# Cross-attention over two modalities, eight cores: the second modality's value products in three passes on split operands

## The chip, the cores and the metric

One Trainium2 chip, all eight cores. Each core works on two of sixteen batches; the weights are the same on every core. The metric is the time of one execution on the device in microseconds, on the slowest core, median over runs. An engine's short names are those of the profile: PE is TensorE's matmuls, PEld its weight loads, DVE VectorE, ACT ScalarE, POOL GpSimd, SP the queue that issues the DMAs.

## What is computed

For each modality m (0: `ctx_512`, 1: `fside_BxSxS_0`; 256 rows of 256 columns a batch) the text x (256 rows of 512) attends to it, both are added to x, and a layer norm and a linear layer follow:

```python
def _cma(x1, x2, ln1_g, ln1_b, ln2_g, ln2_b, Wq, bq, Wk, bk, Wv, bv, Wo, bo):
    x1n = _ln(x1, ln1_g, ln1_b)
    x2n = _ln(x2, ln2_g, ln2_b)
    q = x1n @ Wq + bq
    k = x2n @ Wk + bk
    v = x2n @ Wv + bv
    attn = jax.nn.softmax(jnp.einsum('bqe,bke->bqk', q, k) * scale, axis=-1)
    ctx = jnp.einsum('bqk,bke->bqe', attn, v)
    return ctx @ Wo + bo
out_a = _cma(text, audio, ...)
out_v = _cma(text, video, ...)
output = out_a + out_v + text
residual = output
output = _ln(output, ln_g, ln_b) @ fc_W + fc_b
return output + residual
```

## The kernel before

The weights are joined first. Wk with Wq gives `M` (512 x 256 for each modality, `joined_weights`, from the loaded tiles `qk0`, `qk1`), and Wv with Wo gives `WA` (256 x 512 for each modality, `output_weights`, from `vo0`, `vo1`). Each `vo` tile holds four slices e of 128 rows: 258 columns of Wv and bias, then 512 columns of Wo. One product `output_weights(i)` is one half (128 rows) of a WA: four matmuls of 128 x 128 by 128 x 512, one for each e. There are four such products, in the order `WA_ORDER` = 0, 2, 1, 3, so i = 0 and 2 belong to modality 0, and i = 1 and 3 to modality 1. All four are done on plain float32.

Other products are done on split operands: ACT writes a high part of type fp32r (`hi_...`), DVE or POOL the difference to it as a low part (`lo_...`), and PE makes three passes (high by high, high by low, low by high; `passes`). That is so for `project` (M by the turned x), `output` (context by WA) and `linear` (turned y by fc).

The stages, in PE's order: join the weights of modality 0 and 1 (`joined_weights`), with the turns of x (`turn_z1`) and of the contexts (`turn_z2`) and the projections t (`project_batch`, `project`) between them; the row terms of the scores (`row_terms`, `row_term_columns`); the scores (`scores(k)`, k = 2 m + batch), the products of `output_weights`, the turned probabilities (`turn_probs`), the contexts (`context`); the constant rows of the output and of the linear layer (`constant_row`); `output(n)` for the four tiles of 128 rows; and for each tile `turn_y` and `linear`, and the result stored.

Every engine runs a list of calls, written out by hand at the end of its block, strictly in order, and waits for semaphores at each. There is no scheduler. What stands behind a waiting call on an engine waits too. Calls that matter here:

- DVE: `output_row(m, e)` (line 794) adds a slice's bias products to `c_row`; `lo_M`, `norm_ctx`, `row_max`, `exp_biases`, `invert`, `lo_WA`, `shift_row` (parts of `c_row`), `linear_row` (parts of `f_row`), `lo_fc`, `lo_c`, `residual`, `y_moments`, `lo_y`.
- ACT: `hi_M`, `query_product`, `bias_product`, `evict_z2`, `exp`, `normalise`, `hi_WA`, `evict_probs`, `hi_fc`, `hi_row`, `hi_c`, `constant_row` (copies an evicted row), `centre_y`, `hi_y`.
- POOL: `sum_bias_products`, `sum_products` (on `u_prod`), `lo_row`, `residual_row(n)` (x plus the constant row), `add_linear_row(n)`, `rstd_y`.

Matmuls, copies and subtractions go through helpers, so many of them have one line in the profile: 277 for a matmul, 529 for an ACT copy, 707 and 710 for DVE's low parts, 964 for POOL's low parts, 967 for its sums. The names behind the arrow tell them apart: `turn<-vo` and `prod<-vo` are the products of `output_weights`, `turn` and `prod` being the two sets of four PSUM banks; `z1T,M` is a projection, `z2T,tT` scores, `ident,probs` a turn of probabilities, `WA,z1T` an output, `fc,M` a linear layer.

Of the kernel before, what the change touches and what calls it, by code (L numbers as in the profile page):

```python
# [15 lines left out]
F32R = mybir.dt.float32r  # L16
# [3 lines left out]
P = 128  # L20
# [12 lines left out]
def build(nc, a):  # L33
# [25 lines left out]
    with ctx:  # L59
# [22 lines left out]
        vo = [sb(f"vo{m}", [P, EC, W_COLS]) for m in (0, 1)]  # L82
        M = sb("M", [P, 2, 2, DC, KW], F32R)
        fcW = sb("fcW", [P, DC, D])
# [41 lines left out]
        fc = sb("fc", [P, 2, DC, D], F32R)  # L126
        fill = sb("fill", [P, 2 * EC * W_COLS - 2 * DC * D])
# [16 lines left out]
        fc_hi, fc_lo = hi_lo(fc)  # L144
        y, yn = z1, z2T
# [25 lines left out]
        c_parts, f_parts = sem("c_parts"), sem("f_parts")  # L171
        row_hi_done, row_lo_done = [[sem(f"{r}_row_{h}_done") for r in ("c", "f")] for h in ("hi", "lo")]
# [26 lines left out]
        WA_ORDER = (0, 2, 1, 3)  # L199

# [74 lines left out]
        def _(pe):  # L275
# [101 lines left out]
            def output_weights(i):  # L377

                k = WA_ORDER[i]
                m, j = divmod(k, D2C)  # L380
                if m == 0:
                    pe.wait_ge(t_ready, D2C + j + 1)
                else:
                    pe.wait_ge(zc_ready, D2C + j + 1)
                at = slice(j * P, (j + 1) * P)
                for e in range(EC):
                    pe.wait_ge(vo_loaded[m][e // 2], 16)
                    last = mm(WA_banks[k][:], vo[m][:, e, at], vo[m][:, e, KW:], e == 0, e == EC - 1)
                last.then_inc(WA_full, 1)
# [94 lines left out]
            scores(0)  # L484
            turn_z2(2)
            project(2)
            row_terms()
            project(3)
            turn_z2(3)
            key_term(1)  # L490
            row_term_columns()
            scores(1)
            output_weights(0)
            output_weights(1)
            scores(2)
            turn_probs(0)
            output_weights(2)
            scores(3)
            turn_probs(1)
# [24 lines left out]
        def _(act):  # L524
# [115 lines left out]
            query_product(0, 1)  # L640
            query_product(0, 2)
# [8 lines left out]
            evict_t(1)  # L650
            evict_z2(0)
            evict_z2(1)
            hi_M(1, 0)
            hi_M(1, 1)
            hi_M(1, 2)
            hi_M(1, 3)
            query_product(1, 0)
            query_product(1, 1)
            query_product(1, 2)
            bias_product(1, 2)  # L660
            evict_z2(2)
            query_product(1, 3)
            bias_product(1, 3)
            row_terms()
            exp(0)
            hi_fc(0)
            normalise(0)
            hi_WA(0)
            evict_z2(3)
            hi_WA(1)  # L670
            hi_fc(1)
            exp(1)
            evict_probs(0)
            normalise(1)
            exp(2)
            normalise(2)
            evict_probs(1)
            hi_WA(2)
            hi_fc(2)
            exp(3)  # L680
            evict_probs(2)
            hi_WA(3)
            hi_c(0)
            normalise(3)
            evict_probs(3)
            hi_row(1)
            hi_row(0)
# [12 lines left out]
            centre_y(3)  # L700
# [4 lines left out]
        def _(dve):  # L705
# [5 lines left out]

            def lo_fc(c):
# [249 lines left out]
        def _(pool):  # L962
# [34 lines left out]

            def sum_bias_products(m):
# [28 lines left out]
            rstd_x(0)  # L1027
# [52 lines left out]
```

## Time and profile before

| | |
|---|---|
| median of 3 runs | 100.04 us (99.91 to 100.28) |
| the profiled execution | 99.92 us |
| its span on the slowest core (core 0) | 98.1 us (the cores: 97.3 to 98.1) |
| granted clock of PE | 0.998 to 1.000 of 2.4 GHz on all cores |
| PE busy | 92.9 us, 95% |
| DVE, ACT, POOL busy | 56%, 43%, 31% |
| DMA | 9.48 MB read, 1.05 MB written; the loads end about 35 us after the start |

Times inside the execution are counted in microseconds from the first instruction of the span. A group of matmuls in the timeline lasts a little into the next one, because the matmuls are pipelined: what one group costs is the distance from its start to the start of the next. A plain float32 matmul is recorded as two, so four of them make x8; an fp32r matmul is recorded as one.

### The profile page before, as it was taken

Reading aid. Unit: us, or ns where it says so; the run is one execution under the profiler, and the core shown is the slowest. Engines: PE = TensorE matmul, PEld = TensorE weight load, DVE = VectorE, ACT = ScalarE, POOL = GpSimd, SP = SyncE. Lnnn points to the kernel's source line nnn. Section 1 sums busy time; section 2 is a strip of 40 time slices with the busy share of each in tenths; the row PEclk is TensorE's granted clock in tenths of the full one; section 3 lists DMA queues with packets and bytes.
Section 4 is the critical chain, followed back from the end, with each engine's and each line's share of the span. In section 5 each row is a group of like instructions: output and inputs, shape, how many; then the busy total and the mean of one; then the engine's idle time right before and its main releaser. Section 6 shows DMA issues by size and latency. Waiting matters only on the chain.

```text
span 98.1 us, 1350 instructions; the slowest of 8 cores (97.3 to 98.1 us)
## 1 busy us (share of the span) xinstructions
PE 92.9 (95%) x452; PEld 73.5 (75%) x452; DVE 55.1 (56%) x128; ACT 42.0 (43%) x92; POOL 30.8 (31%) x44
## 2 busy tenths in 40 slices
PE   5996899998999999999999999999999999999980
PEld 5994688987989875895458474689887888878880
DVE  1006468865775900085896999980549755801831
ACT  5022169304359942009419837777270435422000
POOL 6001240359304059200000000000999402999000
PEclk9999999999999999999999999999999999999999
DMA  0999999999999500000000000000000000000272
GB/s 18 260 269 288 289 297 311 324 336 323 314 316 327 198 6 0 7 0 0 0 0 0 0 0 0 0 0 0 0 0 7 0 0 0 0 0 3 78 268 89
DMA packets 4477, 10.62 MB, mean 108 GB/s; under 512 B 499, under 2 KB 755, under 8 KB 4470
## 3 DMA queue, kind: packets, MB, share of 16 engines
q1 hardware_dynamic: 4326, 10.51, 33.8%
q8 instruction: 4, 0.07, 0.3%
q10 hardware_dynamic: 144, 0.02, 0.1%
q14 instruction: 3, 0.02, 0.1%
HBM read 9.48 MB, written 1.05 MB: 107 GB/s over the span
## 4 chain that ended last, share of the span: by engine, by line
PE 85%; DMA 7%; DVE 4%; POOL 1%; issue 1%; ACT 0%; SPq 0%; POOLq 0%
PE prod L277 39%; PE turn L277 38%; DMA x_in<-in_x_dram 7%; DVE x_bn L729 1%; PE turn L307 1%; DVE z L737 1%; PE turn L406 1%; PE prod L406 1%; PE prod L360 1%; PE prod L445 1%; PE turn L445 1%; PE turn L360 1%; POOL x_rstd L985 1%; DVE z L858 0%; DVE z1T L707 0%
## 5 line engine op out<-in xcount | busy, mean ns | idle before, releaser
L277 PE MATMUL prod<-qk 128*128 128x258 f32 x64 | 15.3, 388 | 0.8 <-DMA qk<-in_qk_dram 0.8
L277 PEld LDWEIGHTS prod<-qk 128*128 128x128 f32 x64 | 12.0, 195 | 2.7 <-DMA qk<-in_qk_dram 1.2
L277 PE MATMUL turn<-z1T,M 128*128 128x256 f32 (+1 forms) x72 | 12.4, 325 | 0.4 <-DVE z1T L707 0.4
L277 PEld LDWEIGHTS turn<-z1T,M 128*128 128x128 f32 x72 | 10.4, 188 | 1.9 <-issue 0.6
L964 POOL TENSOR_TENSOR row_parts<-c_row,row_parts 128x512 fp32r<-128x512 f32 x1 | 1.3, 1267 | 28.8 <-ACT row_parts L529 28.8
L967 POOL TENSOR_TENSOR u_prod<-u_prod 128x514 f32<-128x514 f32 x6 | 6.9, 1159 | 8.6 <-ACT u_prod L529 8.3
L529 ACT ACTIVATE z1T<-turn 128x256 fp32r<-128x256 f32 (+1 forms) x10 | 3.8, 428 | 7.9 <-PE turn L307 7.4
L277 PE MATMUL turn<-vo 128*128 128x512 f32 x16 | 7.2, 592 | 0.0
L277 PE MATMUL prod<-vo 128*128 128x512 f32 x16 | 7.2, 592 | 0.0
L707 DVE TENSOR_TENSOR z1T<-turn,z1T 128x256 fp32r<-128x256 f32 (+1 forms) x10 | 4.5, 474 | 4.6 <-ACT z1T L529 4.5
L1023 POOL TENSOR_TENSOR z<-z,f_row 128x512 f32<-128x512 f32 x4 | 5.1, 1286 | 5.6 <-ACT f_row L529 5.6
L529 ACT ACTIVATE u_prod<-qk 128x257 f32<-128x257 f32 x8 | 4.0, 508 | 6.6 <-DMA qk<-in_qk_dram 5.9
L729 DVE BATCH_NORM_STATS2 x_bn<-x_in 128x6 f32<-128x512 f32 x4 | 2.6, 682 | 6.5 <-DMA x_in<-in_x_dram 6.5
L277 PE MATMUL turn<-fc,M 128*128 128x512 f32 x24 | 6.1, 403 | 0.0
L801 DVE SCALAR_TENSOR_TENSOR c_row<-vo,c_row 128x512 f32<-128x512 f32 x8 | 6.0, 748 | 0.1
L277 PE MATMUL turn<-ones 128*128 128x128 f32 x22 | 5.1, 429 | 1.1 <-DVE ones L862 1.1
L277 PE MATMUL prod<-WA,z1T 128*128 128x512 f32 x24 | 6.0, 399 | 0.0
L277 PE MATMUL prod<-fc,M 128*128 128x256 f32 (+1 forms) x36 | 6.0, 319 | 0.0
L277 PE MATMUL turn<-WA,z1T 128*128 128x512 f32 x24 | 5.9, 395 | 0.0
L529 ACT ACTIVATE z2T<-z,y_mv 128x512 f32<-128x512 f32 x4 | 2.9, 725 | 6.7 <-DVE y_mv L847 6.7
L277 PEld LDWEIGHTS prod<-fc,M 128*128 128x128 f32 x36 | 5.2, 188 | 0.6
L277 PEld LDWEIGHTS turn<-ones 128*128 128x128 f32 x22 | 4.8, 331 | 1.1 <-DVE ones L862 1.1
(119 smaller groups left out, 171.7 us busy)
## 6 DMA issues: line engine op xcount, KB each, us to landing
qk<-in_qk_dram SPq DMA_DIRECT2D x8, 385.0 KB, 10.6
vo<-in_vo_dram SPq DMA_DIRECT2D x4, 770.0 KB, 17.7
x_in<-in_x_dram SPq DMA_DIRECT2D x2, 512.0 KB, 8.7
fcW<-in_L_xattn_fc_W_dram SPq DMA_DIRECT2D x1, 1024.0 KB, 18.6
out_dram<-z SPq DMA_DIRECT2D x3, 256.0 KB, 2.6
z<-in_ctx_dram SPq DMA_DIRECT2D x1, 512.0 KB, 13.4
z<-in_fside_BxSxS_dram SPq DMA_DIRECT2D x1, 512.0 KB, 15.6
out_dram<-z SPq DMA_DIRECT2D x2, 128.0 KB, 1.8
```

Of the source, the lines that this page charges most:

```text
L277: return nc.tensor.matmul(out, l, r, start=start, stop=stop)
L307: last = nc.tensor.transpose(z1T_banks[k][:, n * P:(n + 1) * P], z1[:, n, k * P:(k + 1) * P], ident[:])
L360: last = nc.tensor.transpose(z2T_banks[k][:, n * P:(n + 1) * P], z2[:, m, n, j * P:(j + 1) * P], ident[:])
L406: last = nc.tensor.transpose(s_banks[k][:, kt * S + t * P:kt * S + (t + 1) * P], probs[:, k, t, kt * P:(kt + 1) * P], ident[:])
L445: last = nc.tensor.transpose(y_banks[n][:, c * P:(c + 1) * P], yn[:, n, c * P:(c + 1) * P], ident[:])
L529: return nc.scalar.activation(out, in_, ACT.Identity if "bias" in kw else ACT.Copy, **kw)
L707: return nc.vector.tensor_tensor(out, in_, h.bitcast(F32), ALU.subtract)
L729: nc.vector.bn_stats(x_bn[:, n, :], x_in[:, n, :]).then_inc(x_bn_done, 1)
L801: nc.vector.scalar_tensor_tensor(c_row[:], vo[m][:, e, KW:], vo[m][:, e, BV:BV + 1], c_row[:], ALU.mult, ALU.add).then_inc(c_parts, 1)
L964: return nc.gpsimd.tensor_tensor(out, in_, h.bitcast(F32), ALU.subtract)
L967: return nc.gpsimd.tensor_tensor(out, a, b, ALU.add)
L1023: nc.gpsimd.tensor_tensor(y[:, n, :], y[:, n, :], f_row[:], ALU.add).then_inc(yf_ready, 1)
```

## The change

The two products of modality 1 (`SPLIT_VO`) are done in three passes. ACT copies each slice of `vo1` into `vo1_hi` (fp32r, `hi_vo`), and POOL subtracts (`lo_vo`); the low part is written over the loaded slice, so `lo_vo` waits until `output_row(1, e)` has read it. `vo1_hi` lies where `z1` and `u_prod` lay, so `hi_vo` waits for POOL's last sums. The low part of fc is likewise written over the loaded `fcW`, and waits for `linear_row`; the turned probabilities `PT` are written over `tT`. Tiles `vo0_lo` and `vo0_hi` exist as names of memory only: modality 0 stays as it was. The lists of all engines but SP are put in another order. The part of the title "ones made first" has no line in the diff: the first two instructions of DVE make `ones` and `ones_r` before and after.

```diff
-        vo = [sb(f"vo{m}", [P, EC, W_COLS]) for m in (0, 1)]
+        loaded = ExitStack()
+        vo = [sb(f"vo{m}", [P, EC, W_COLS], stack=loaded) for m in (0, 1)]
+        fcW = sb("fcW", [P, DC, D], stack=loaded)
+        loaded.close()
+        vo_lo = [sb(f"vo{m}_lo", [P, EC, W_COLS], F32R) for m in (0, 1)]
+        fc_lo = sb("fc_lo", [P, DC, D], F32R)
...
-        fc = sb("fc", [P, 2, DC, D], F32R)
-        fill = sb("fill", [P, 2 * EC * W_COLS - 2 * DC * D])
+        fc_hi = sb("fc_hi", [P, DC, D], F32R)
+        vo0_hi = sb("vo0_hi", [P, EC, W_COLS], F32R)
+        fill = sb("fill", [P, EC * W_COLS - DC * D])
+        second = ExitStack()
+        z1 = sb("z1", [P, TILES, D], stack=second)
+        u_prod = sb("u_prod", [P, DC + EC, D2 + 1], stack=second)
+        second.close()
+        vo1_hi = sb("vo1_hi", [P, EC, W_COLS], F32R)
...
-        y, yn = z1, z2T
+        vo_hi = (vo0_hi, vo1_hi)
+        y, yn, PT = z1, z2T, tT
...
+        SPLIT_VO = [(1, e) for e in range(EC)]
...
                 for e in range(EC):
-                    pe.wait_ge(vo_loaded[m][e // 2], 16)
-                    last = mm(WA_banks[k][:], vo[m][:, e, at], vo[m][:, e, KW:], e == 0, e == EC - 1)
+                    if (m, e) in SPLIT_VO:
+                        pe.wait_ge(vo_hi_done[m][e], 1)
+                        pe.wait_ge(vo_lo_done[m][e], 1)
+                        for q, (l, r) in enumerate(passes(vo_hi[m][:, e, at], vo_lo[m][:, e, at], vo_hi[m][:, e, KW:], vo_lo[m][:, e, KW:])):
+                            last = mm(WA_banks[k][:], l, r, e == 0 and q == 0, e == EC - 1 and q == 2)
+                    else:
+                        pe.wait_ge(vo_loaded[m][e // 2], 16)
+                        last = mm(WA_banks[k][:], vo[m][:, e, at], vo[m][:, e, KW:], e == 0, e == EC - 1)
...
+            def hi_vo(m, e):
+                act.wait_ge(vo_loaded[m][e // 2], 16)
+                act.wait_ge(M_full, 2 * DC)
+                if m:
+                    act.wait_ge(u_sums, 6)
+                copy(vo_hi[m][:, e, :], vo[m][:, e, :]).then_inc(vo_hi_done[m][e], 1)
...
             def lo_fc(c):
 
                 dve.wait_ge(fc_hi_done, c + 1)
+                dve.wait_ge(f_parts, c + 1)
...
+            def lo_vo(m, e):
+                pool.wait_ge(vo_hi_done[m][e], 1)
+                pool.wait_ge(c_parts, m * EC + e + 1)
+                less(vo_lo[m][:, e, :], vo[m][:, e, :], vo_hi[m][:, e, :]).then_inc(vo_lo_done[m][e], 1)
...
             sum_products(1)
+            lo_vo(1, 0)
+            lo_vo(1, 2)
+            lo_vo(1, 1)
+            lo_vo(1, 3)
             lo_row(0)
```

In ACT's list `hi_vo(1, 0)` and `hi_vo(1, 1)` stand behind `row_terms`, `hi_vo(1, 2)` behind `exp(0)`, and `hi_vo(1, 3)` behind `evict_z2(3)`. `hi_WA(0)` now stands behind `evict_probs(0)` and `hi_fc(1)`, ahead of `exp(1)`, and on DVE `lo_WA(0)` stands ahead of `invert(1)` and `row_max(2)`.

On PE, from the first scores of the kernel to the second product of value and output weights (line 277 before is line 287 after). Before:

```order
L277 MATMUL turn<-z2T,tT 128x256 x4
L360 MATMUL prod<-ident,z 128x128 x4
L277 MATMUL turn<-z1T,M 128x512 x12
L277 MATMUL prod<-z1T,M 4x512 x8
L277 MATMUL turn<-z1T,M 128x512 x12
L360 MATMUL prod<-ident,z 128x128 x4
L277 MATMUL prod<-ones,u_part 128x1 x2
L349 MATMUL prod<-ident,probs 128x4 x4
L277 MATMUL prod<-u_part,ones 128x2
L277 MATMUL turn<-z2T,tT 128x256 x4
L277 MATMUL turn<-vo 128x512 x4
L277 MATMUL prod<-vo 128x512 x4
```

After:

```order
L287 MATMUL turn<-z2T,tT 128x256 x8
L287 MATMUL prod<-z1T,M 4x512 x8
L287 MATMUL turn<-z1T,M 128x512 x12
L370 MATMUL prod<-ident,z 128x128 x4
L287 MATMUL prod<-ones,u_part 128x1 x2
...
L287 MATMUL turn<-z1T,M 128x512 x12
L287 MATMUL turn<-vo 128x512 x4
...
L287 MATMUL prod<-z2T,tT 128x256 x4
L287 MATMUL prod<-vo_hi 128x512
L287 MATMUL prod<-vo_lo,vo_hi 128x512
L287 MATMUL prod<-vo_hi,vo_lo 128x512
```

The second scores moved up to the first, row_terms (the 4x512 rows) moved ahead of project(2), and project(3) moved from there to behind the row-term columns. The last three rows repeat for each of four slices and are the second product; two more scores and a turn of probabilities now stand ahead of it.

On DVE, from the statistics of the second context (`ctx_bn`) to the low parts of M for modality 1. Before:

```order
L751 TENSOR_SCALAR z<-z,ctx_mv,ctx_rstd 128x256 x4
L724 TENSOR_SCALAR u_col<-turn 128x2
L743 BN_STATS ctx_bn<-z 128x6 x4
L746 BN_AGGR ctx_mv<-ctx_bn 128x2 x4
L751 TENSOR_SCALAR z<-z,ctx_mv,ctx_rstd 128x256 x4
L710 SCALAR_TENSOR_TENSOR M<-prod,g1s,M 128x258 x4
L801 SCALAR_TENSOR_TENSOR c_row<-vo,c_row 128x512
```

After:

```order
L776 BN_STATS ctx_bn<-z 128x6 x4
L779 BN_AGGR ctx_mv<-ctx_bn 128x2 x4
L757 TENSOR_SCALAR u_col<-turn 128x2
L784 TENSOR_SCALAR z<-z,ctx_mv,ctx_rstd 128x256 x4
L834 SCALAR_TENSOR_TENSOR c_row<-vo,c_row 128x512 x4
L737 SCALAR_TENSOR_TENSOR M<-prod,g1s,M 128x258 x4
L834 SCALAR_TENSOR_TENSOR c_row<-vo,c_row 128x512
L810 TENSOR_REDUCE neg_max<-turn 128x2
L784 TENSOR_SCALAR z<-z,ctx_mv,ctx_rstd 128x256 x4
```

The first norm_ctx moved behind u_col (key_term), four output_rows moved ahead of the low parts of M, and the second norm_ctx behind them.

On POOL, from the last sum of modality 1 to the first rows of the linear layer. Before:

```order
L967 TENSOR_TENSOR u_part<-u_prod 128x257
L964 TENSOR_TENSOR row_parts<-c_row,row_parts 128x512
L964 TENSOR_TENSOR row_parts<-f_row,row_parts 128x512
L1018 TENSOR_TENSOR x_in<-x_in,c_row 128x512 x4
L1023 TENSOR_TENSOR z<-z,f_row 128x512 x2
```

After:

```order
L1000 TENSOR_TENSOR u_part<-u_prod 128x257
L997 TENSOR_TENSOR vo_lo<-vo,vo_hi 128x770 x4
L997 TENSOR_TENSOR row_parts<-c_row,row_parts 128x512
L997 TENSOR_TENSOR row_parts<-f_row,row_parts 128x512
L1056 TENSOR_TENSOR x_in<-x_in,c_row 128x512 x2
L1061 TENSOR_TENSOR z<-z,f_row 128x512
L1056 TENSOR_TENSOR x_in<-x_in,c_row 128x512 x2
```

Four subtractions of 770 columns are new, and the first addition of the linear row (`z<-z,f_row`) moved between the second and the third residual row.

## Rows read from the trace of the kernel before

**Rows 1.** Busy times on the page: us (share of the span) x instructions.

```profile
PE 92.9 (95%) x452; PEld 73.5 (75%) x452; DVE 55.1 (56%) x128; ACT 42.0 (43%) x92; POOL 30.8 (31%) x44
```

**Rows 2.** The chain that ended last, on the page, by engine.

```profile
PE 85%; DMA 7%; DVE 4%; POOL 1%; issue 1%; ACT 0%; SPq 0%; POOLq 0%
```

**Rows 3.** Waits of PE: for whom, us in total, times, longest.

```profile
PE turn L277 <- DVE z1T L707: 0.4, 1, 0.4
```

**Rows 4.** Timeline of PE, 28 to 51 us: start, us, operation, xcount.

```profile
28.90 1.04 PE L360 MATMUL turn<-ident,z 128*128 128x128 f32 x8
...
31.52 1.89 PE L277 MATMUL turn<-z2T,tT 128*128 128x256 f32 x8
...
33.60 3.02 PE L277 MATMUL turn<-z1T,M 128*128 128x512 f32 x12
36.45 2.01 PE L277 MATMUL prod<-z1T,M 128*4 128x512 f32 x8
38.30 2.93 PE L277 MATMUL turn<-z1T,M 128*128 128x512 f32 x12
41.07 0.60 PE L360 MATMUL prod<-ident,z 128*128 128x128 f32 x4
...
42.52 1.97 PE L277 MATMUL turn<-z2T,tT 128*128 128x256 f32 x8
44.33 3.60 PE L277 MATMUL turn<-vo 128*128 128x512 f32 x8
47.77 3.60 PE L277 MATMUL prod<-vo 128*128 128x512 f32 x8
```

**Rows 5.** Timeline of PE, 70 to 84 us.

```profile
70.65 2.95 PE L277 MATMUL turn<-WA,z1T 128*128 128x512 f32 x12
73.43 2.96 PE L277 MATMUL prod<-WA,z1T 128*128 128x512 f32 x12
...
76.70 2.96 PE L277 MATMUL turn<-WA,z1T 128*128 128x512 f32 x12
...
83.16 0.60 PE L445 MATMUL turn<-ident,z2T 128*128 128x128 f32 x4
```

**Rows 6.** Timeline of DVE, 27 to 48 us.

```profile
27.25 0.16 DVE L724 TENSOR_SCALAR u_col<-turn 128x2 f32<-128x2 f32 x1 [1.00 <-PE turn L277]
...
30.48 1.38 DVE L751 TENSOR_SCALAR z<-z,ctx_mv,ctx_rstd 128x256 f32<-128x256 f32 x4 [1.48 <-POOL ctx_rstd L985]
31.78 1.66 DVE L710 SCALAR_TENSOR_TENSOR M<-prod,g1s,M 128x258 fp32r<-128x258 f32 x4
...
45.44 2.32 DVE L801 SCALAR_TENSOR_TENSOR c_row<-vo,c_row 128x512 f32<-128x512 f32 x3
```

**Rows 7.** DMA issues on the page: xcount, KB each, median us to landing.

```profile
vo<-in_vo_dram SPq DMA_DIRECT2D x4, 770.0 KB, 17.7
```

**Rows 8.** Timeline of ACT, 44 to 46 us.

```profile
44.30 0.47 ACT L577 ACTIVATE probs<-turn,exp_bias 128x256 f32<-128x256 f32 x1 [5.21 <-DVE exp_bias L788]
...
45.21 0.72 ACT L529 ACTIVATE fc<-fcW,vec 128x512 fp32r<-128x512 f32 x1
```

**Rows 9.** Groups on POOL, by form: xcount, busy us, mean ns, idle before.

```profile
L967 POOL TENSOR_TENSOR u_prod<-u_prod 128x514 f32<-128x514 f32 x6 | 6.9, 1159 | 8.6 <-ACT u_prod L529 8.3
L1018 POOL TENSOR_TENSOR x_in<-x_in,c_row 128x512 f32<-128x512 f32 x4 | 5.5, 1406 | 0.0
L1023 POOL TENSOR_TENSOR z<-z,f_row 128x512 f32<-128x512 f32 x4 | 5.1, 1286 | 5.6 <-ACT f_row L529 5.6
...
L964 POOL TENSOR_TENSOR row_parts<-f_row,row_parts 128x512 fp32r<-128x512 f32 x1 | 1.7, 1739 | 0.0
```

**Rows 10.** Timeline of DVE, 79 to 81 us.

```profile
79.69 0.69 DVE L841 TENSOR_TENSOR z<-turn,x_in 128x512 f32<-128x512 f32 x1 [1.62 <-PE turn L277]
80.42 0.69 DVE L845 BATCH_NORM_STATS2 y_bn<-z 128x6 f32<-128x512 f32 x1
```

**Rows 11.** The chain that ended last, in order of time, from DVE back to PE.

```profile
23.65 0.14 issue
```

More of the change, by code:

```diff
@@ L171, in build @@
         c_parts, f_parts = sem("c_parts"), sem("f_parts")
+        vo_hi_done, vo_lo_done = [[[sem(f"vo{m}_{e}_{h}_done") for e in range(EC)] for m in (0, 1)] for h in ("hi", "lo")]
         row_hi_done, row_lo_done = [[sem(f"{r}_row_{h}_done") for r in ("c", "f")] for h in ("hi", "lo")]
@@ L484, in _ @@
             scores(0)
+            scores(1)
+            row_terms()
+            project(2)
             turn_z2(2)
-            project(2)
-            row_terms()
+            key_term(1)
+            turn_z2(3)
+            row_term_columns()
             project(3)
[L489 to L492, printed above, removed]
             output_weights(0)
-            output_weights(1)
             scores(2)
             turn_probs(0)
+            scores(3)
+            output_weights(1)
+            turn_probs(1)
             output_weights(2)
-            scores(3)
-            turn_probs(1)
             output_weights(3)
@@ L640, in _ @@
             query_product(0, 1)
+            bias_product(0, 3)
             query_product(0, 2)
@@ L650, in _ @@
             evict_t(1)
+            bias_product(1, 2)
             evict_z2(0)
@@ L654, in _ @@
             hi_M(1, 1)
+            bias_product(1, 3)
+            query_product(1, 0)
             hi_M(1, 2)
             hi_M(1, 3)
-            query_product(1, 0)
             query_product(1, 1)
             query_product(1, 2)
-            bias_product(1, 2)
+            query_product(1, 3)
+            row_terms()
+            hi_vo(1, 0)
+            hi_vo(1, 1)
             evict_z2(2)
-            query_product(1, 3)
-            bias_product(1, 3)
-            row_terms()
             exp(0)
+            hi_vo(1, 2)
             hi_fc(0)
+            evict_z2(3)
+            hi_vo(1, 3)
             normalise(0)
+            evict_probs(0)
+            hi_fc(1)
             hi_WA(0)
-            evict_z2(3)
-            hi_WA(1)
-            hi_fc(1)
             exp(1)
-            evict_probs(0)
             normalise(1)
             exp(2)
+            hi_WA(1)
+            exp(3)
+            hi_WA(2)
             normalise(2)
+            hi_fc(2)
             evict_probs(1)
-            hi_WA(2)
-            hi_fc(2)
-            exp(3)
+            hi_fc(3)
             evict_probs(2)
             hi_WA(3)
+            normalise(3)
+            hi_row(0)
+            hi_row(1)
+            evict_probs(3)
             hi_c(0)
[L684 to L687, printed above, removed]
             hi_c(1)
+            hi_c(2)
             constant_row(0)
-            hi_c(2)
-            hi_fc(3)
             hi_c(3)
             centre_y(0)
+            constant_row(1)
+            hi_y(0)
             centre_y(1)
-            hi_y(0)
             centre_y(2)
-            constant_row(1)
             hi_y(1)
+            centre_y(3)
             hi_y(2)
-            centre_y(3)
             hi_y(3)
@@ L890, in _ @@
             lo_z1(1, 3)
+            ctx_moments(1)
+            key_term(0)
             norm_ctx(0)
-            key_term(0)
-            ctx_moments(1)
-            norm_ctx(1)
+            output_row(0, 0)
+            output_row(0, 1)
+            output_row(0, 2)
+            output_row(0, 3)
             lo_M(1, 0)
@@ L947, in _ @@
             residual(2)
+            lo_y(0)
             y_moments(2)
-            lo_y(0)
+            lo_fc(3)
+            lo_y(1)
             residual(3)
-            lo_y(1)
+            y_moments(3)
             lo_y(2)
-            y_moments(3)
             lo_y(3)
@@ L996, in rstd_y, with lo_vo @@
                 rstd(y_ve[:, n:n + 1], y_rstd[:, n:n + 1], y_mv[:, n, 1:2], 1, y_stats, n + 1, y_ve_done, n + 1, y_rstd_done)
+            def lo_vo(m, e):
+                pool.wait_ge(vo_hi_done[m][e], 1)
+                pool.wait_ge(c_parts, m * EC + e + 1)
+                less(vo_lo[m][:, e, :], vo[m][:, e, :], vo_hi[m][:, e, :]).then_inc(vo_lo_done[m][e], 1)
             def sum_bias_products(m):
@@ L1045, in _ @@
             rstd_y(2)
+            add_linear_row(1)
             add_linear_row(2)
```

66 lines of the change are left out of this document (29 added, 37 removed).

## Prediction

> **What bounds the kernel now.** I read the page's busy times first. TensorE (PE) is busy for 92.9 us of a span of 98.1 [rows 1]. Next the chain that ended last: 85% of it is PE, and 7% the DMA that brings x at the start [rows 2]. Then the waits of PE: the latest of them is 0.4 us, behind z1T on VectorE [rows 3], and it lies at 23.8 us, where the chain returns to PE [rows 11]. From there to the last matrix product PE never waits. So the time is the sum of what PE is given, plus any wait that the new order brings. VectorE (DVE) is at 56%, ScalarE (ACT) at 43%, GpSimd (POOL) at 31% [rows 1]: they cost only where they are late.
>
> **1. The two products of modality 1.** One product of value and output weights, four matmuls of 512 columns on plain float32 operands, appears as eight records, and the next group starts 3.44 us behind it (44.33 to 47.77) [rows 4]. Twelve fp32r matmuls of 512 columns, four slices by three passes as in the new code, take 2.78 (70.65 to 73.43) [rows 5] and 2.77 (project(3), 38.30 to 41.07); behind a transpose on plain float32 they take 2.85 (project(2), 33.60 to 36.45) [rows 4]. Both new products stand behind float32 work, so I charge that entry of 0.08 and take 2.86. Gain 2 x (3.44 - 2.86) = **1.16 us**; without entries 2 x (3.44 - 2.78) = 1.32.
> Closer packing is possible on paper: float32 makes four sweeps of 512 columns per matmul, 3.44 / 16 = 0.215 us a sweep, while the fp32r rows show 2.78 / 12 = 0.232 [rows 4, 5]. At 0.215 a product would be 2.58 and the gain 1.72. The rows nearest to the new work are fp32r, so I keep them. The Trainium skill (TensorE: Matmul & The Clock Gate, Back-to-back issue gap) gives N / 2.4 + 2.5 ns, about 216 ns for 512 columns whatever the type; by it the gain would be 1.70 (an estimate). The float32 rows agree with that rule, the fp32r rows lie 7% above it.
>
> **2. The PE order around the scores.** Before, project(2), row_terms and project(3) ran in one block of fp32r (33.60 to 41.07) [rows 4]. Now project(3) stands alone behind the small float32 matmuls of row_term_columns and pays one more entry: 2.85 for 2.77, a **loss of 0.08**. Counts and shapes on PE are otherwise the same.
>
> **3. What must be ready earlier.** scores(1) comes right behind scores(0) and reads the same tT and z2T, so it waits for nothing. Row_terms then starts at 31.52 + 2 x 1.73 = 34.98 (scores: 1.89 less the 0.16 by which it overlaps the next group) [rows 4] instead of 36.45, and needs all eight low parts of M and all query products. On DVE norm_ctx(0) now stands behind key_term(0) (27.25) and takes 1.38 [rows 6]: it ends at 28.75, and PE starts turn_z2(0) at 28.90 [rows 4]. Next to a busy POOL it could end 0.15 too late; I take 0. Four output_rows, now ahead of lo_M(1,*), take 4 x 0.74 (three took 2.32 with the tail) [rows 6], to about 31.7; the halves of vo0 are there, issued by 9.7 with a median of 17.7 to landing [rows 7]. The four low parts of M (1.66 in one piece) [rows 6] interleave with ACT, where bias_product(1,3) and query_product(1,0) stand between the halves of hi_M: they end near 33.9, and the last query product near 34.6. Cushion 0.4, cost 0; were the DMA late by more than that, everything behind would be late with it.
>
> **4. The split of vo1.** ACT gets four copies of 770 columns; 512 columns out of SBUF take 0.72 [rows 8], so some 0.95 each. They wait for POOL's last sums, since vo1_hi lies on u_prod: two of 1.16 [rows 9] and one of half that size, from 34.6 to about 37.7. hi_vo(1,0) and (1,1) fill a gap of ACT's up to 39.6. exp(0) began at 44.30, 1.78 behind the end of row_term_columns at 42.52 [rows 4, 8]; that end moves up by 1.05 (project(3), 2.77, goes behind it, scores(1), 1.73, ahead), to 41.47, and an output_row lies between, so exp(0) is near 43.5, and hi_vo(1,2), behind it, ends at 45.3.
> POOL makes the low parts in the order 0, 2, 1, 3, so three of them wait for that 45.3. Its operations with two inputs of 512 or 514 columns take 1.16 to 1.74 [rows 9]; 770 columns are 1.5 times that, 1.74 to 2.61, and three end at 50.5 to 53.1. PE reaches output_weights(1) at 41.47 + 2.85 + 3.44 + 1.73 + 0.44 + 1.73 = 51.66 (project(3), output_weights(0), scores(2), turn_probs(0), scores(3)). Slice 1 is needed at 52.4 and ready by 48.8 to 50.5; slice 3 is needed at 53.8 and ready by 50.5 to 53.1. **Cost 0**, cushion 0.7 at the worst row.
>
> **5. The softmax chain.** ACT and DVE serve it in turns; hi_WA(0) now stands ahead of exp(1) on ACT, lo_WA(0) ahead of invert(1) on DVE. I walked both with the durations of their like instructions: every turn_probs finds its input 0.4 to 0.6 early, the tightest turn_probs(3) behind normalise(3). Cost 0, with 0 to 0.4 kept for the range. PE's own work is the cover; what comes later than that is paid in full.
>
> **6. The last stage.** Count from T, the start of output(0), 70.65 before [rows 5]. DVE now does lo_fc(2) and lo_c(3) behind y_moments(0). residual(0) starts at T + 2.98; it and the statistics take 0.73 each (79.69 to 80.42) [rows 10], the aggregate 0.1, lo_fc 0.66 to 0.9, lo_c(3) 0.69: ready at T + 5.9 to 6.15. output(2) wants it at T + 6.05 (76.70) [rows 5]. Cost 0 to 0.15, taken as 0.
> POOL has add_linear_row(0) between the residual rows. It waits for the linear row: constant_row(1) ends near T + 6.2 on PE, ACT's copy at T + 6.85. Then 1.29 and residual_row(2) at 1.41 [rows 9] end at T + 9.55. residual(2) on DVE, at 79.69 = T + 9.04 before [rows 10], runs at T + 9.58; lo_y(0) is next (0.62), then the statistics (0.73 + 0.21), and centre_y(2) on ACT (0.72, like the copy of [rows 8]) ends at T + 12.56. PE wants turn_y(2) at 83.16 = T + 12.51 [rows 5], and a hand-over takes 0.14 [rows 11]. PE waits **0.19 us**, a wait that was not there. lo_fc(3) and lo_y(0) are ready before linear(0) needs them.
>
> **Sum.** 1.16 - 0.08 - 0.19 = 0.89 us less. The profiled execution took 99.92 us (span 98.1 and 1.8 around it), so 99.03 for one like it; it stood 0.12 under the median of 100.04, so the forecast median is **99.15**. "Ones made first" adds nothing: DVE's first two instructions are those of before.
>
> **Rivals.**
> A. The full gain. turn_y(2) is not late and entries are free: 100.04 - 1.32 = 98.7. Or fp32r sweeps pack like float32's: 1.72 - 0.08 - 0.19 = 1.45, giving 98.6. For it: PE's rows are very regular. Against: the fp32r groups shown all need 0.23 a sweep. Chance 0.14.
> B. Small lateness in several places: turn_z2(0) 0.15, output(2) 0.15, turn_probs 0.1 to 0.4. It takes 0.4 to 0.7 of the gain, 99.6 to 99.9: no difference that can be told. For it: cushions of 0.4 on engines that must all keep step. Chance 0.17.
> C. Slower: POOL's low parts are late. Slice 3 is needed at 53.8; above (53.8 - 45.3) / 3 = 2.8 us for one, PE waits; at 3.1 the gain is gone, and at 3.4 (2.3 for 512 columns) PE waits 1.7 and the kernel takes 99.15 + 1.7 = 100.85. For it: the low part of f_row took 1.74 where sums of 514 columns took 1.16, as DVE was working beside it [rows 9]. Against: even that row gives 2.6, and DVE is mostly idle from 45.3 to 51. Chance 0.09, its milder forms included.
>
> **The numbers.** Forecast 0.60. A difference of 0.5%, 0.5 us, is about what a measurement of this kernel can tell; faster is below 99.54. The forecast and A are faster (0.74), B is the same (0.17), C slower (0.09). The range goes down to 98.6 for A and up to 99.9, which takes in B.
>
> **What would show it.** 24 records for the products of vo1, 2.8 to 2.9 us each, and 3.44 still for vo0; among PE's waits turn_y(2) for 0.1 to 0.3 and none on vo_lo; POOL's low parts at 1.7 to 2.6. It is wrong if those exceed 2.8, if PE waits for M or the query products ahead of row_terms or for probs ahead of turn_probs, or if the new products take something else than 2.8 to 2.9.

## The result, and the profile after

| | before | after |
|---|---|---|
| median | 99.99 us (6 runs) | 98.67 us (6 runs) |
| ratio of the times | | 0.9862, 95% interval 0.9832 to 0.9892 |
| PE busy on the slowest core | 92.9 us | 91.9 us |
| DVE, ACT, POOL busy, share | 56%, 43%, 31% | 58%, 46%, 38% |

The kernel is 1.4% faster: the medians differ by 1.32 us, where 0.89 us was forecast. The profiled execution of the changed kernel is the slowest of its six (100.25 us, left out of the ratio): on core 7 PE waited 2.5 us for its weights near the start and the core's granted clock was 0.983, so the rows below are those of core 0, the core that stands for before as well.

PE's waits on it (for whom, us in total, times, longest):

```profile
PE prod L287 <- DMA qk<-in_qk_dram: 1.9, 1, 1.9
PE turn L287 <- DVE ones L895: 1.1, 1, 1.1
PE turn L287 <- DVE z1T L734: 0.4, 1, 0.4
```

They are places where PE waited before the change too (before had one more, of 0.2 us, at a transpose), all within the first 24 us. There is no wait on vo_hi, vo_lo, probs or M, and none at turn_y(2), for which 0.1 to 0.3 us was forecast. The timeline of PE from the first scores:

```profile
31.21 3.62 PE L287 MATMUL turn<-z2T,tT 128*128 128x256 f32 x16
34.48 2.22 PE L287 MATMUL prod<-z1T,M 128*4 128x512 f32 x8
36.53 2.94 PE L287 MATMUL turn<-z1T,M 128*128 128x512 f32 x12
39.31 0.60 PE L370 MATMUL prod<-ident,z 128*128 128x128 f32 x4
...
41.26 3.04 PE L287 MATMUL turn<-z1T,M 128*128 128x512 f32 x12
44.13 3.60 PE L287 MATMUL turn<-vo 128*128 128x512 f32 x8
47.57 1.89 PE L287 MATMUL prod<-z2T,tT 128*128 128x256 f32 x8
49.29 0.60 PE L422 MATMUL turn<-ident,probs 128*128 128x128 f32 x4
49.73 1.89 PE L287 MATMUL prod<-z2T,tT 128*128 128x256 f32 x8
51.27 0.58 PE L287 MATMUL prod<-vo_hi 128*128 128x512 f32 x1
...
54.26 0.60 PE L422 MATMUL turn<-ident,probs 128*128 128x128 f32 x4
54.69 3.60 PE L287 MATMUL turn<-vo 128*128 128x512 f32 x8
...
60.91 0.60 PE L422 MATMUL prod<-ident,probs 128*128 128x128 f32 x4
...
69.16 2.95 PE L287 MATMUL turn<-WA,z1T 128*128 128x512 f32 x12
...
81.72 0.65 PE L461 MATMUL turn<-ident,z2T 128*128 128x128 f32 x4
```

The scores ahead of the first new product start at 49.73 and take 1.72, as those at 47.57 do, so the product has 51.45 to 54.26: 2.81 us. (Its first record starts at 51.27, inside the scores: where matmuls of two kinds meet, the records overlap, so I charge the group ahead with what the same group costs elsewhere.) The second has 54.69 + 3.44 = 58.13 to 60.91: 2.78. Modality 0 still takes 3.44, as in [rows 4]. project(3), alone behind small matmuls, takes 2.87 (41.26 to 44.13); project(2), now inside the fp32r block, 2.78.

The calls of the other engines that the prediction placed, from the timelines of POOL, DVE and ACT:

```profile
38.54 1.84 POOL L997 TENSOR_TENSOR vo_lo<-vo,vo_hi 128x770 fp32r<-128x770 f32 x1 [1.04 <-ACT vo_hi L545]
45.11 5.37 POOL L997 TENSOR_TENSOR vo_lo<-vo,vo_hi 128x770 fp32r<-128x770 f32 x3 [4.72 <-ACT vo_hi L545]
...
34.79 3.18 DVE L784 TENSOR_SCALAR z<-z,ctx_mv,ctx_rstd 128x256 f32<-128x256 f32 x4
...
44.41 0.75 DVE L796 TENSOR_SCALAR tT<-turn,u_col 128x512 f32<-128x512 f32 x1
51.75 0.75 DVE L737 SCALAR_TENSOR_TENSOR WA<-turn,vec,WA 128x512 fp32r<-128x512 f32 x1 [6.58 <-ACT WA L545]
...
78.79 0.69 DVE L874 TENSOR_TENSOR z<-turn,x_in 128x512 f32<-128x512 f32 x1 [2.21 <-POOL x_in L1056]
...
80.93 0.72 ACT L545 ACTIVATE z2T<-z,y_mv 128x512 f32<-128x512 f32 x1 [1.08 <-DVE y_mv L880]
```

The last three low parts run from 45.11 to 50.48, and DVE stands idle from 45.2 to 51.75. They lie in the longest gap of DVE. The experiments show that this is no detail.

Since the start differs by the DMAs, I read every run by three stretches of PE, all eight cores of it (the median stands here; cores at full clock agree within 0.06, but for one core of e5): from the first scores (rows `turn<-z2T,tT`) to output(0), from there to linear(0), and from there to the start of the last result on DVE.

| run | scores to output(0) | output(0) to linear(0) | linear(0) to the last result |
|---|---|---|---|
| before | 39.13 | 12.87 | 11.95 |
| after | 37.94 | 12.95 | 11.82 |
| e1 order only | 39.20 | 12.95 | 11.82 |
| e2 split, old order | 39.69 | 12.87 | 11.83 |
| e3 residual rows first | 37.93 | 12.88 | 11.82 |
| e4 POOL's low parts twice | 41.49 | 12.96 | 11.81 |
| e5 three products split | 37.28 | 12.91 (one core 14.04) | 11.84 |
| e6 two passes | 37.39 | 12.95 | 11.81 |
| e7 fc in one tile | 37.94 | 12.96 | 11.96 |
| e8 all four split | 39.66 (cores at full clock) | 12.95 | 11.93 |
| e9 three split, POOL as in the change | 37.28 | 12.96 | 11.82 |
| e10 three split, lo_fc early | 37.28 | 12.90 | 11.84 |
| e11 split, old order, low parts on DVE | 38.62 | 12.87 | 11.82 |

So the change gains 1.19, loses 0.08 and gains 0.13: 1.24 us in the trace. The rest to the medians' 1.32 lies within their spread.

### The profile page after: what moved, and what is told of

The parts are those of the page before. It is cut to its first block, busy times and chain, and to the rows that moved or that the text cites. A ratio compares the mean times of both kernels' runs of the same rounds, so it can differ in the third digit from the quotient of the medians.

```text
span 98.5 us, 1392 instructions; the slowest of 8 cores (95.9 to 98.5 us)
## 1 busy us (share of the span) xinstructions
PE 91.9 (93%) x460; PEld 75.2 (76%) x460; DVE 56.8 (58%) x128; ACT 45.5 (46%) x96; POOL 37.7 (38%) x48
## 4 chain that ended last, share of the span: by engine, by line
PE 87%; DMA 8%; DVE 1%; SPq 1%; issue 0%; ACT 0%
PE prod L287 41%; PE turn L287 38%; DMA qk<-in_qk_dram 8%; PE turn L317 2%; PE turn L461 1%; PE prod L370 1%; PE prod L422 1%; PE prod L461 1%; PE turn L422 1%; PE turn L370 1%; DVE z L891 0%; DVE z1T L734 0%; SPq L231 0%; ACT z1T L545 0%; SPq L228 0%
## 5 line engine op out<-in xcount | busy, mean ns | idle before, releaser
L287 PE MATMUL prod<-qk 128*128 128x258 f32 x64 | 16.1, 401 | 2.5 <-DMA qk<-in_qk_dram 2.5
L997 POOL TENSOR_TENSOR vo_lo<-vo,vo_hi 128x770 fp32r<-128x770 f32 x4 | 7.2, 1824 | 5.8 <-ACT vo_hi L545 5.8
L737 DVE SCALAR_TENSOR_TENSOR WA<-turn,vec,WA 128x512 fp32r<-128x512 f32 x2 | 1.5, 752 | 8.0 <-ACT WA L545 8.0
L1056 POOL TENSOR_TENSOR x_in<-x_in,c_row 128x512 f32<-128x512 f32 x4 | 5.1, 1284 | 1.7 <-ACT c_row L545 1.7
L287 PE MATMUL prod<-fc_hi,M 128*128 128x256 f32 (+1 forms) x24 | 5.7, 319 | 0.0
L287 PE MATMUL turn<-fc_hi,M 128*128 128x512 f32 x16 | 5.5, 402 | 0.0
```

What stands on the lines that cost most here:

```text
L287: return nc.tensor.matmul(out, l, r, start=start, stop=stop)
L997: return nc.gpsimd.tensor_tensor(out, in_, h.bitcast(F32), ALU.subtract)
L1056: nc.gpsimd.tensor_tensor(x_in[:, n, :], x_in[:, n, :], c_row[:], ALU.add).then_inc(res_ready, 1)
```

## The experiments

### e1: the new order without the split

```diff
-        SPLIT_VO = [(1, e) for e in range(EC)]
+        SPLIT_VO = []
...
-            hi_vo(1, 0)
...
-            lo_vo(1, 0)
```

> The changed kernel with both products of modality 1 back on plain float32 (no vo_hi, no vo_lo work), its order, memory and all else kept. My theory: the gain is PE's products alone, 2 x (3.44 - 2.79) = 1.30 us, so from the first scores to output(0) PE takes 37.93 + 1.30 = 39.23 us and the kernel 98.67 + 1.3 = 99.97, that is 0 within 0.3 of the kernel before. Rival (the new order itself gives the gain, the split little): the stage stays near 37.9 to 38.5 and the time under 99.4.

Measured: ratio to before 1.0001 (0.9981 to 1.0021); the first stretch is 39.20. The new order by itself gives nothing: it costs 0.07 in the first stretch and 0.08 in the second. The last stretch is 0.13 shorter, as e1 keeps the memory of the change (see e7), so that all three together are as before. The split is worth 39.20 - 37.94 = 1.26 us.

Where the 0.07 lies can be read from PE's rows of e1, and one more of before (the last of the block):

```profile
36.44 2.93 PE L287 MATMUL turn<-z1T,M 128*128 128x512 f32 x12
39.20 0.60 PE L370 MATMUL prod<-ident,z 128*128 128x128 f32 x4
...
41.15 3.02 PE L287 MATMUL turn<-z1T,M 128*128 128x512 f32 x12
44.01 3.60 PE L287 MATMUL turn<-vo 128*128 128x512 f32 x8
```

```profile
33.24 0.60 PE L360 MATMUL prod<-ident,z 128*128 128x128 f32 x4
```

project(3) takes 2.86 for 2.77, but project(2) takes 2.76 for 2.85, so the two entries cancel. The small matmuls between (transposes, key_term and row_term_columns) take 41.15 - 39.20 = 1.95, where before they took (33.60 - 33.24) + (42.52 - 41.07) = 1.81: 0.14 more. Scores and row terms give 0.06 back.

### e2: the split in the old order

The split and the memory of the change, with the lists of before; only output_row and the calls for vo1 are put into gaps.

```diff
             row_terms()
+            hi_vo(1, 0)
+            hi_vo(1, 1)
+            hi_vo(1, 2)
+            hi_vo(1, 3)
             exp(0)
...
             sum_products(1)
+            lo_vo(1, 0)
+            lo_vo(1, 1)
+            lo_vo(1, 2)
+            lo_vo(1, 3)
```

> The split and the new memory in the order of calls of before; only output_row and the calls of hi_vo and lo_vo moved into gaps of DVE (34 to 42 us), ACT (39 to 44) and POOL (from 40.7). My theory: the same gain without the new order, scores to output(0) 39.13 - 1.30 = 37.83 us, the kernel 98.5 to 98.7. Rival (the new order was needed to hide the split): POOL's four low parts, 1.82 each from 40.7, end at 48.0, and if they come later than PE wants slice 3 (49.9) PE waits; then the stage is over 38.3 and the time over 99.2.

Measured: ratio 1.0029 (1.0006 to 1.0051). The whole gain is gone, but not as either theory said: the low parts were in time, and PE waits at scores(2), for tT. The timelines of POOL, DVE, ACT and PE:

```profile
42.02 7.33 POOL L997 TENSOR_TENSOR vo_lo<-vo,vo_hi 128x770 fp32r<-128x770 f32 x4 [1.04 <-ACT vo_hi L545]
...
42.30 0.68 DVE L810 TENSOR_REDUCE neg_max<-turn 128x2 f32<-128x512 f32 x1
42.90 0.74 DVE L796 TENSOR_SCALAR tT<-turn,u_col 128x512 f32<-128x512 f32 x1
...
43.82 1.97 DVE L805 TENSOR_SCALAR r_sb<-r_sum,r 128x4 f32<-128x4 f32 x2
45.71 0.15 DVE L819 TENSOR_TENSOR top<-neg_max,r_sb 128x2 f32<-128x2 f32 x1
45.89 1.66 DVE L821 TENSOR_TENSOR exp_bias<-top,r_sb 128x2 f32<-128x2 f32 x1
...
48.64 0.17 DVE L825 RECIPROCAL exp_inv<-exp_sum 128x2 f32<-128x2 f32 x1 [1.09 <-ACT probs L600]
...
47.59 0.47 ACT L600 ACTIVATE probs<-turn,exp_bias 128x256 f32<-128x256 f32 x1 [3.44 <-DVE exp_bias L821]
...
52.36 2.00 PE L287 MATMUL prod<-z2T,tT 128*128 128x256 f32 x8 [1.53 <-DVE tT L796]
```

The same two operations in the changed kernel, with POOL idle:

```profile
41.96 0.36 DVE L805 TENSOR_SCALAR r_sb<-r_sum,r 128x4 f32<-128x4 f32 x2
...
43.08 0.16 DVE L821 TENSOR_TENSOR exp_bias<-top,r_sb 128x2 f32<-128x2 f32 x1
```

While POOL subtracts, DVE's operations that read PSUM keep their time (0.68, 0.74), and some tiny ones with their operands in SBUF wait: two on four columns last 1.97 us for 0.36, and one on two columns 1.66 for 0.16. Not every one does: `top`, in between, takes 0.15, and the reciprocal, with one operand, 0.17. exp(0) starts at 47.59 for 44.30 [rows 8], 3.3 us late. So POOL can hold DVE back for a whole instruction. The Trainium skill (SBUF — State Buffer, SBUF: two separate sides) has this as a rule: the two engines share a port pair that is locked for a whole instruction, for a GpSimd operation on the one side and, on the other, VectorE's in a two-port mode or with two inputs in SBUF; whoever starts first has it. The rows agree, down to two columns.

### e3: residual rows first

```diff
             residual_row(1)
-            add_linear_row(0)
             residual_row(2)
             residual_row(3)
+            add_linear_row(0)
```

> The changed kernel with POOL's four residual rows ahead of the first add_linear_row, as before the change. My theory: that call made output(3) and turn_y(2) late, so output(0) to linear(0) goes from 12.96 us back to 12.87 and nothing else moves: 98.6, no difference that timing can tell. Rival (the 0.09 is PE's own, from matmuls placed elsewhere): the stage stays at 12.96.

Measured: ratio 0.9849 (0.9816 to 0.9882), and 12.88 us in the second stretch. So 0.07 of the 0.08 was that call.

### e4: the low parts twice

```diff
+                less(fill[:, 0:W_COLS], vo[m][:, e, :], vo_hi[m][:, e, :]).then_inc(scratch, 1)
+                scratch_used.append(1)
+                pool.wait_ge(scratch, len(scratch_used))
                 less(vo_lo[m][:, e, :], vo[m][:, e, :], vo_hi[m][:, e, :]).then_inc(vo_lo_done[m][e], 1)
```

> The changed kernel with every low part of vo1 computed twice on POOL, once into unused memory: 3.7 to 3.8 us a slice for 1.82. My theory: three slices from 45.1 us end at 56.3 to 56.5 where PE wants the last at 53.6, so PE waits 0.3 for slice 1 and in all 2.7 to 2.9 us, and the kernel takes 101.4 to 101.6. Rival (the cushion is larger, or later waits swallow part): under 100.5.

Measured: ratio 1.0393 (1.0342 to 1.0443) to before. The slowest cores of both runs in it had a granted clock of 0.983, so I go by the stretches: on the seven cores of the profiled execution at full clock (0.997 and more) the first is 41.49, 3.55 us more than the change. PE's waits, and two operations of DVE beside POOL:

```profile
PE prod L288 <- POOL vo_lo L998: 3.1, 2, 2.1
```

```profile
53.42 1.50 DVE L820 TENSOR_TENSOR top<-neg_max,r_sb 128x2 f32<-128x2 f32 x1
...
55.03 2.30 DVE L845 SCALAR_TENSOR_TENSOR f_row<-fcW,vec,f_row 128x512 f32<-128x512 f32 x1
```

A late low part stops PE where the prediction's third rival put it. It is worse than I expected by 0.7. Most of that is the start of the three late pairs, 45.67 for 45.11, after r_sb had been held up on DVE; each pair takes the 3.7 expected.

### e6: two passes

```diff
-                            last = mm(WA_banks[k][:], l, r, e == 0 and q == 0, e == EC - 1 and q == 2)
+                            if q < 2:
+                                last = mm(WA_banks[k][:], l, r, e == 0 and q == 0, e == EC - 1 and q == 1)
```

> The changed kernel without the third pass (low by high) of the two products of modality 1: eight matmuls of 512 columns less, and the output lacks that term. Theory (PE is the bound and every pass is paid at 0.232): first scores to output(0) 37.94 - 1.86 = 36.08 us, the kernel 1.9 under the changed one. Rival (the softmax chain, with cushions of some 0.3 to 0.6, becomes the bound): PE waits at turn_probs, 36.5 or more.

Measured: ratio 0.9809 (0.9769 to 0.9849). PE gives up 1.86 us of work and gets back 0.55; the rival was right. PE's waits:

```profile
PE prod L287 <- DVE c_row L860: 0.5, 1, 0.5
...
PE turn L423 <- ACT probs L546: 0.4, 1, 0.4
```

The first comes at context(2), behind shift_row(1), the second at turn_probs(1), behind normalise(1). At turn_probs(1) PE came 0.93 us early and waited 0.5 of it, by the starts of its rows, so the slack there was 0.4, as step 5 of the prediction had it (0.4 to 0.6). But the tight places are turn_probs(1) and context(2), not turn_probs(3), which the prediction named.

### e7: fc_hi and fc_lo in one tile

```diff
-        fc_lo = sb("fc_lo", [P, DC, D], F32R)
+        fill_fc = sb("fill_fc", [P, DC, D])
...
-        fc_hi = sb("fc_hi", [P, DC, D], F32R)
-        vo0_hi = sb("vo0_hi", [P, EC, W_COLS], F32R)
+        fc = sb("fc", [P, 2, DC, D], F32R)
+        fc_hi, fc_lo = fc[:, 0], fc[:, 1]
```

> The changed kernel with fc_hi and fc_lo side by side in one tile again, where the kernel before had them, in place of fc_lo over the loaded fcW. Theory (the linear stage became 0.13 us shorter, 11.95 to 11.82, because of where fc_lo lies in memory): linear(0) to the last result goes back to 11.95. Rival (the order of calls does it): it stays at 11.82.

Measured: 98.61 us in one run, and 11.96 in the last stretch, on all eight cores within 0.03: the 0.13 comes from where fc_lo lies. With one tile, twelve matmuls take 2.80 (85.00 to 87.80):

```profile
85.00 2.96 PE L287 MATMUL prod<-fc,M 128*128 128x512 f32 x12
87.80 0.60 PE L461 MATMUL prod<-ident,z2T 128*128 128x128 f32 x4
```

In the changed kernel the same twelve start at 84.97, and the turn behind them at 87.72: 2.75. The address of fc_lo alone does not decide it: in e8 fc_lo lies where the change has it, but fc_hi and what lies behind it are moved, and the last stretch is 11.93. Why the place matters was not tried.

### e5, e9, e10: a third product in three passes

The second product of modality 0 is split too (`SPLIT_WA = (1, 2, 3)`). ACT makes vo0_hi in two gaps; DVE makes seven of the eight low parts in its idle stretch.

```diff
-                    if (m, e) in SPLIT_VO:
+                    if k in SPLIT_WA:
...
             evict_t(3)
+            lo_vo(1, 1)
+            lo_vo(1, 2)
+            lo_vo(1, 3)
+            dve.wait_ge(WA_full, 1)
+            lo_vo(0, 0)
+            lo_vo(0, 1)
+            lo_vo(0, 2)
+            lo_vo(0, 3)
             lo_WA(0)
```

> Beyond the change: the second product of modality 0 is also done in three passes, its high parts made by ScalarE in two gaps; seven of the eight low parts are made by VectorE in its idle stretch (45.1 to 51.7 us), one by GpSimd; residual rows first. Theory (a product in three passes saves 0.65 us of PE wherever its parts are ready in time, and VectorE alone, with GpSimd still, makes them in about 0.9 us each): first scores to output(0) 37.94 - 0.65 = 37.29 us, output(0) to linear(0) 12.88, the kernel 0.7 under the changed one. Rival (VectorE's seven low parts push lo_WA(0) and the softmax chain behind them late): the stage at 37.6 or more, a wait of PE at turn_probs(1).

The first stretch is 37.28, as expected: one more product, 0.66 us more. But the time did not follow: ratio 0.9863 (0.9841 to 0.9886), as the change. One core, core 1, was 1.1 us behind the others, in the second stretch; of the other three runs only the spans are known, and core 1 has the longest in them as well. DVE and POOL on that core (the first two rows), and POOL on another:

```profile
72.70 1.89 DVE L741 SCALAR_TENSOR_TENSOR fc_lo<-fcW,vec,fc_hi 128x512 fp32r<-128x512 f32 x1
...
69.03 5.02 POOL L1068 TENSOR_TENSOR x_in<-x_in,c_row 128x512 f32<-128x512 f32 x4 [1.71 <-ACT c_row L545]
```

```profile
68.91 5.56 POOL L1068 TENSOR_TENSOR x_in<-x_in,c_row 128x512 f32<-128x512 f32 x4 [1.70 <-ACT c_row L545]
```

It looks like the same exclusion, and a race: lo_fc(2) has two inputs in SBUF and comes within about 0.1 us of the start of POOL's fourth residual row. On seven cores DVE gets in first (its lo_fc(2) takes 0.73) and POOL's four rows take 5.56, 0.5 more; on core 1 POOL goes first and DVE loses 1.1, lo_c(3) is late and output(2) waits. In e5 I had put the residual rows first, as in e3. Two ways out: e9 puts add_linear_row(0) back between the residual rows, and e10 leaves POOL as in e5 and moves lo_fc on DVE:

> The version with three products split, but POOL's calls in the order of the change (add_linear_row(0) between the residual rows). In the run before, one core needed 14.04 us from output(0) to linear(0) where the others needed 12.9: its lo_fc(2) on VectorE took 1.89 us beside GpSimd's residual rows. Theory (the two engines exclude each other, and the change's order keeps GpSimd idle while lo_fc(2) runs): 12.96 us on all eight cores, the kernel 98.6 - 0.65 = 98.0. Rival (core 1 was late for a reason of its own): it stays at 14.0 there and the time at 98.6.

> Three products split, residual rows first, and lo_fc(2) and lo_fc(3) moved on VectorE to just behind lo_c(2), before GpSimd's residual rows are far. Theory: no clash is left and turn_y(2) is in time: output(0) to linear(0) 12.87 to 12.90 us on all cores, the kernel 97.9. Rival (VectorE's two low parts hold up residual_row(0) and with it residual(0)): 13.0 or more.

```diff
             lo_c(2)
+            lo_fc(2)
+            lo_fc(3)
+            lo_c(3)
             residual(0)
             y_moments(0)
-            lo_fc(2)
-            lo_c(3)
...
-            lo_fc(3)
```

Measured: e9 ratio 0.9817 (0.9781 to 0.9852), 12.94 to 12.96 on all cores. e10 ratio 0.9797 (0.9769 to 0.9824), 12.89 to 12.90 on all cores, 98.02 us against 100.02 before: the fastest version of this study, though the interval does not part it from e9. The late core is gone in both. They ran on another chip than e5, so by themselves they do not rule out that core 1 of e5's chip was late for a reason of its own; but on that chip e6, e7 and e8 ran too, with POOL's order of the change, and core 1 took 12.95 to 12.96 in them. The low parts on DVE, on core 2 of e5:

```profile
46.62 4.45 DVE L738 TENSOR_TENSOR vo_lo<-vo,vo_hi 128x770 fp32r<-128x770 f32 x5 [0.18 <-ACT vo_hi L545]
```

That is 0.89 us for one, against 1.82 on POOL.

### e8: all four products split, all low parts on POOL

```diff
-        SPLIT_VO = [(1, e) for e in range(EC)]
+        SPLIT_VO = [(m, e) for m in (0, 1) for e in range(EC)]
...
             sum_products(1)
+            lo_vo(0, 0)
+            lo_vo(0, 1)
+            lo_vo(0, 2)
+            lo_vo(0, 3)
             lo_vo(1, 0)
```

Besides, vo0_hi gets a place in memory of its own, ahead of `qk`, which moves fc_hi and all behind it, and three output_rows go further back on DVE.

> All four products in three passes, all eight low parts on GpSimd, in a row from 37.5 us on. By PE alone the stage from first scores to output(0) would be 37.94 - 1.30 = 36.64. Theory (GpSimd with two operands in SBUF and VectorE with two, or even a small one, exclude each other for a whole instruction, as r_sb took 1.97 for 0.36 and exp_bias 1.66 for 0.16 beside the low parts in the run on the old order): the row terms and exp biases on VectorE at 41 to 44 us are held back by 1 to 2 us each, exp(0) comes 2 to 4 us late, and PE waits 1.5 us or more: stage at 38.0 or more. Rival (they only share bandwidth): 37.2 or less.

Measured: 101.84 us in two runs. In the profiled one four cores at full clock show 39.66 in the first stretch (the other four, at a granted clock of 0.983, 41.3). PE had 1.30 us less to do than in the change and took 1.72 more. On core 2, at full clock, DVE, POOL and PE:

```profile
41.65 2.80 DVE L809 TENSOR_SCALAR r_sb<-r_sum,r 128x4 f32<-128x4 f32 x2
...
44.55 1.70 DVE L825 TENSOR_TENSOR exp_bias<-top,r_sb 128x2 f32<-128x2 f32 x1
...
37.08 9.15 POOL L1001 TENSOR_TENSOR vo_lo<-vo,vo_hi 128x770 fp32r<-128x770 f32 x5
...
49.47 1.96 PE L287 MATMUL prod<-z2T,tT 128*128 128x256 f32 x8 [2.45 <-ACT z2T L545]
```

Two operations on four columns last 2.80 us, and one on two columns 1.70. exp(0) starts at 46.29 behind them, after ACT has stood idle for 4.9 us, so it is not ACT's added copies that make it late. The exclusion was used here to foretell a loss, and it held.

### e11: the old order with the low parts on DVE

```diff
             exp_biases(0)
+            lo_vo(1, 0)
+            lo_vo(1, 1)
+            lo_vo(1, 2)
+            lo_vo(1, 3)
             invert(0)
```

> The split in the order of calls of before, as in the second run, but with the four low parts made by VectorE behind exp_biases(0), 0.9 us each, and GpSimd idle. Theory (what that run lost came from GpSimd and VectorE excluding each other, not from the order of PE): exp(0) is back at 44.3 to 44.5, no wait of PE at scores(2), first scores to output(0) near 37.85 us, the kernel 1.3 to 1.4 under the one before. Rival (the order of PE leaves too little time for any split): PE waits for low parts or at scores(2), 38.5 or more.

Measured: ratio 0.9916 (0.9888 to 0.9944), first stretch 38.62, between the two theories. exp(0) is back at 44.20, and PE waits 0.4 us at scores(2), behind evict_t(3), which DVE reaches late after 3.57 us of low parts:

```profile
44.09 3.57 DVE L734 TENSOR_TENSOR vo_lo<-vo,vo_hi 128x770 fp32r<-128x770 f32 x4
...
50.22 0.75 DVE L796 TENSOR_SCALAR tT<-turn,u_col 128x512 f32<-128x512 f32 x1
```

```profile
51.02 1.99 PE L287 MATMUL prod<-z2T,tT 128*128 128x256 f32 x8 [0.42 <-DVE tT L796]
```

Keeping the engines apart returns 1.07 of the 1.86 us that e2 was behind its own forecast (39.69 - 37.83). Of the other 0.79, some 0.7 shows at scores(2), which starts 0.6 us late and runs 0.1 longer: the low parts stand ahead of invert(0) and evict_t(3) in DVE's list. In the new order evict_t(3) is done at 45.2, long before scores(2) wants it. So the order earns nothing by itself (e1), and in the old order neither of the two places tried for the low parts gave the whole gain. Whether a third would, behind evict_t(3) for instance, was not tried.

## Why the prediction was right, and where it was off

- What bounds the kernel: right. PE stays without a wait from 24 us on, and one more product split gives 0.66 us at once (e5).
- Step 1, the products: 1.16 forecast, 1.26 measured (e1 against after). The mis-sized term is the entry of 0.08 a product; the groups took 2.81 and 2.78, hence 0.03 at most. The reading behind it was wrong as well. project(2) does take 2.85 behind transposes, but those transposes cost 0.36 (33.24 to 33.60), where four others cost 0.44 (41.07 to 41.51) [rows 4]: the 0.08 is where the rows are divided, and the two together cost no more. Behind the tiny matmuls of row_term_columns there is such an entry, 2.87 for project(3), but plain float32 scores pay it there too (1.81 from 42.52 to 44.33 [rows 4], for 1.72).
- An fp32r matmul took 2.79 / 12 = 0.233 us, as the fp32r rows said. The formula that the prediction quotes from the Trainium skill (TensorE: Matmul & The Clock Gate, Back-to-back issue gap), given there for a matmul by itself, would by an estimate have made the gain 1.70 in place of 1.26. Here the measurement decides.
- Step 2: a loss of 0.08 forecast, 0.07 measured (e1 against before). The size was luck. project(3) does pay 0.09, but project(2) gains as much by leaving its place, which the step did not count; what is left comes from the small matmuls, 0.14 more, less 0.06 at scores and row terms (e1).
- Step 3: no wait of PE at turn_z2(0) or row_terms, right. But norm_ctx(1), which I did not cost, took 3.18 us beside POOL's sums, 2.3 times the 1.38 of [rows 6]; it made nothing late.
- Step 4: POOL's low parts 1.82 each, at the lower end of 1.74 to 2.61; they began at 45.11 (45.3 forecast), PE reached the product at 51.45 (51.66). Cost 0, right. The reason given, that DVE is mostly idle then, was worth more than I knew: I took the meeting of the two engines for a slowing by a half, and e2 shows an operation of DVE held for the rest of one of POOL's.
- Step 5: no wait at any turn_probs, right, and e6 confirms a cushion of 0.4 at turn_probs(1).
- Step 6: 0.19 forecast, 0.08 measured. residual(2) runs at T + 9.63 (9.58 forecast) and centre_y(2) starts at T + 11.77, but PE starts turn_y(2) at T + 12.56, not 12.70. Two terms were each 0.07 too large: the chain up to centre_y's end (T + 12.49, not 12.56), and the hand-over behind it (0.07, not 0.14). Against before (T + 12.51) turn_y(2) starts 0.05 late, and the transposes take 0.40 for 0.36. The call itself is the cause, as e3 shows.
- Missing from the sum: 0.13 from the place of fc_lo in memory (e7). I read the new tiles only for what they overlap.
- Together: 1.26 - 0.07 - 0.08 + 0.13 = 1.24 against 0.89. Every forecast term had the right sign and the first one is the bulk of the gain, but the time measured, 98.67, is the 98.7 of rival A rather than the 99.15 forecast. Of A's conditions, free entries held nearly in full, and a turn_y(2) in time by half. That A's number was met so well is partly luck: it leaves out the loss of step 2, and the 0.13 from memory is in no case of the prediction.
- Rival C's place was right (e4). The change was far from it, with low parts of 1.82 where C needs 2.8. But a neighbour of it was nearer than any rival named: not POOL late, but DVE held up by POOL. e2 and e8 fell into it.

## What to carry over

Where one engine is busy to 95%, the gain of work taken off it is read from rows of the same shape, to a tenth of a microsecond; whether it arrives depends on the gaps in which the other engines do the added work. On GpSimd such work cost nothing here where VectorE was idle or read PSUM: look for VectorE's small SBUF operations inside the planned stretch, since each can wait for a whole GpSimd instruction. If they meet, give the work to a gap of VectorE: there it took half the time (0.89 for 1.82), and GpSimd stood idle. It still needs a place behind which nothing urgent stands in VectorE's list, as e11 shows.

## What the runs showed of the hardware

- VectorE operations on two columns with operands in SBUF took 1.50 to 1.70 us beside GpSimd's subtractions, and 0.16 without them; a pair on four columns took 1.97 and 2.80, and 0.36 without (e2, e4, e8). Others, such as a reciprocal of two columns (0.17), were not held, and VectorE operations that read PSUM kept their time.
- Where an operation of each engine starts within about 0.1 us of the other's, who gets in first can differ from core to core of one execution (e5).
- Twelve fp32r matmuls of 512 columns took 2.80 us or 2.75, depending on where their moving operand, fc, lay (e7), and 2.78 with a third layout (e8); the runs don't show why.
- A low part of 770 columns took 1.82 us on GpSimd and 0.89 on VectorE.
